# The step sizes of a Mamba layer: softplus as one ScalarE function in place of five functions and sums over three engines

### What is the reference?

```python
x_norm = (x_flat - mu) * jax.lax.rsqrt(var + LN_EPS) * gamma + beta    # 4096 columns of 192 channels
xz = x @ W_in                                    # 192 -> 2 x 384
xr, z = jnp.split(xz, 2, axis=-1)
xc = conv_general_dilated(xr, conv_w, ...)       # 4 taps along the sequence, per channel
xr = jax.nn.silu(xc + conv_b)
dbl = xr @ W_xproj                               # 384 -> 12 + 16 + 16
dt = jax.nn.softplus(dbl[..., :12] @ W_dt + b_dt)
...
def step(h, inp):                                # the scan, in the stage that follows
    dt_t, B_t, C_t, x_t = inp
    h = jnp.exp(dt_t[:, :, None] * A) * h + (dt_t * x_t)[:, :, None] * B_t[:, None, :]
```

### What does the change do?

dt is now written by one ScalarE activation, Softplus, from PSUM with the bias. Abs, Relu, Exp and Ln on ScalarE, 1+x and the sums on GpSimd, the correction and the sums on VectorE and their two buffers are gone. dt times x moves from step T-6 to T-5, the stores of dt from T-7 to T-6, and the pipeline has one step fewer. TensorE's next block of the dt projection now waits for the softplus of the block before last, as it waited for Relu.

```diff
--- before.py
+++ after.py
@@ -100,8 +100,6 @@
         PAD = HALO
 
         DR = 64
-
-        DRAIN = NT - 3
 
         DBL_AT, NORM_AT, CENTRE_AT = 5, 10, 14
         ones = sb("ones_mean", [CH, CH])
@@ -126,8 +124,6 @@
         dbl = sb("dbl", [128, 2, TT])
         part = sb("part", [128, 2, 3, TT], BF16)
         rest = sb("rest", [128, 2, TT])
-        ev = sb("ev", [128, 2, EB, 2, TT])
-        ew = sb("ew", [128, EB, 2, TT])
         dt = sb("dt", [128, 2, 2, EB, TT])
         dtx = sb("dtx", [128, 2, EB, TT])
 
@@ -139,8 +135,7 @@
         s = {k: sem("a_" + k) for k in (
             "weights", "zeroed", "const", "wg", "bias_mm", "bias", "x0", "x1", "x2", "x3", "mean", "centred",
             "squared", "var", "lnv", "rstd", "normed", "proj", "xr", "gate", "halo", "conv_step", "conv",
-            "xs", "xproj", "dbl", "part_step", "parts", "dtproj", "absv", "expv", "onep", "lnw",
-            "relu", "fix", "sum", "dt", "dtx", "sp_go", "pool_go")}
+            "xs", "xproj", "dbl", "part_step", "parts", "dtproj", "dt", "dtx", "sp_go", "pool_go")}
         own = list(s.values())
         s.update(inputs_stored)
 
@@ -187,7 +182,7 @@
             def step(T):
                 if active(T + 1):
                     load(T + 1)
-                c = T - 7
+                c = T - 6
                 if active(c):
                     reach(sp, s["dt"], c, EB, EB)
                     sp.sem_inc(s["sp_go"], 1)
@@ -225,7 +220,7 @@
                     ahead.load(sp, bc_d, row_d, dt_d, dtx_d)
 
             ahead.load_constants(sp)
-            for T in range(NT + 7):
+            for T in range(NT + 6):
                 step(T)
 
         @block.gpsimd
@@ -291,28 +286,11 @@
                 c = T - 2
                 if active(c) or c == NT:
                     edges(c)
-                c = T - 6
-                if active(c) and c < DRAIN:
-                    for e in range(EB):
-
-                        reach(pool, s["lnw"], c, EB, e + 1)
-                        pool.tensor_tensor(ew[:, e], ew[:, e], ev[:, c % 2, e], ALU.subtract).then_inc(s["sum"], 1)
-                        reach(pool, s["sum"], c, EB, e + 1)
-                        pool.tensor_tensor(dt[:, c % 2, :, e, :], ew[:, e], dt[:, c % 2, :, e, :], ALU.add
-                                           ).then_inc(s["dt"], 1)
                 c = T - 5
                 if active(c):
                     split_bc(c)
-                c = T - 5
-                if active(c):
-                    for e in range(EB):
-                        reach(pool, s["expv"], c, EB, e + 1)
-                        reach(pool, s["dt"], c - 1, EB, e + 1)
-                        pool.sem_inc(s["pool_go"], 1)
-                        pool.tensor_scalar(ew[:, e], ev[:, c % 2, e], 1.0, 1.0, ALU.mult, ALU.add
-                                           ).then_inc(s["onep"], 1)
-
-            for T in range(NT + 6):
+
+            for T in range(NT + 5):
                 step(T)
 
         @block.scalar
@@ -335,12 +313,6 @@
                     reach(act, s["var"], c, 1, 1)
                     reach(act, s["rstd"], c, 1, 0)
                     act.activation(lnv[:, :], p_stat[0:CH, :], ACT.Ln, bias=eps[:, 0:1]).then_inc(s["lnv"], 1)
-                c = T - 6
-                if active(c):
-                    for e in range(EB):
-                        reach(act, s["fix"], c, EB, e + 1)
-                        act.activation(ew[:, e], ew[:, e], ACT.Ln).then_inc(s["lnw"], 1)
-
                 c = T - 1
                 if active(c):
                     reach(act, s["lnv"], c, 1, 1)
@@ -351,12 +323,11 @@
                     if active(c):
                         i = (EB * c + e) % 2
                         reach(act, s["dtproj"], c, EB, e + 1)
-                        reach(act, s["sum"], c - 2, EB, e + 1)
-                        act.activation(ev[:, c % 2, e], p_dt[:, i], ACT.Abs, bias=bdt[:, e:e + 1]).then_inc(s["absv"], 1)
                         if e == 0:
                             stored(act, s[f"st_dt{c % 2}"], c, 2, 32)
-                        act.activation(dt[:, c % 2, :, e, :], p_dt[:, i], ACT.Relu, bias=bdt[:, e:e + 1]
-                                       ).then_inc(s["relu"], 1)
+                            reach(act, s["dtx"], c - 2, EB, EB)
+                        act.activation(dt[:, c % 2, :, e, :], p_dt[:, i], ACT.Softplus, bias=bdt[:, e:e + 1]
+                                       ).then_inc(s["dt"], 1)
                     if active(T - 1) and e >= 1:
                         for m in ((0, 1), (2,))[e - 1]:
                             project(T - 1, m)
@@ -365,12 +336,6 @@
                     reach(act, s["centred"], c, 1, 1)
                     reach(act, s["var"], c, 1, 0)
                     act.activation(sq[:, :, :], xt[:, c % XD], ACT.Square).then_inc(s["squared"], 1)
-                c = T - 5
-                if active(c):
-                    for e in range(EB):
-                        reach(act, s["absv"], c, EB, e + 1)
-                        act.activation(ev[:, c % 2, e], ev[:, c % 2, e], ACT.Exp, scale=-1.0).then_inc(s["expv"], 1)
-
                 if active(T - 1):
                     project(T - 1, 3)
                     project(T - 1, 4)
@@ -388,7 +353,7 @@
             act.wait_ge(s["const"], 2)
             act.activation(bias_in[:, :], p_dbl[:, 0:6], ACT.Identity).then_inc(s["bias"], 1)
             act.wait_ge(s["bias"], 1)
-            for T in range(1, NT + 6):
+            for T in range(1, NT + 5):
                 step(T)
 
         @block.vector
@@ -441,16 +406,7 @@
                                           ALU.subtract).then_inc(s["centred"], 1)
                     if active(T - 3):
                         tap(T - 3, n // 6, n % 6)
-                c = T - 6
-                if active(c) and c >= DRAIN:
-
-                    reach(dve, s["dt"], c, EB, 0)
-                    for e in range(EB):
-                        reach(dve, s["lnw"], c, EB, e + 1)
-                        dve.tensor_tensor(ew[:, e], ew[:, e], ev[:, c % 2, e], ALU.subtract).then_inc(s["sum"], 1)
-                        reach(dve, s["sum"], c, EB, e + 1)
-                        dve.tensor_tensor(dt[:, c % 2, :, e, :], ew[:, e], dt[:, c % 2, :, e, :], ALU.add
-                                          ).then_inc(s["dt"], 1)
+                c = T - 5
                 if active(c):
                     for e in range(EB):
                         reach(dve, s["dt"], c, EB, e + 1)
@@ -458,17 +414,10 @@
                             stored(dve, s["st_dtx"], c, 1, 32)
                         dve.tensor_tensor(dtx[:, :, e, :], dt[:, c % 2, :, e, :], xs[:, c % XD, :, e, :], ALU.mult
                                           ).then_inc(s["dtx"], 1)
-                c = T - 5
-                if active(c):
-                    for e in range(EB):
-
-                        reach(dve, s["onep"], c, EB, e + 1)
-                        dve.scalar_tensor_tensor(ev[:, c % 2, e], ew[:, e], 1.0, ev[:, c % 2, e],
-                                                 ALU.subtract, ALU.subtract).then_inc(s["fix"], 1)
 
             step(0)
             weights_times_gamma()
-            for T in range(1, NT + 6):
+            for T in range(1, NT + 5):
                 step(T)
 
         @block.tensor
@@ -500,7 +449,7 @@
             def dt_projection(c, blocks):
                 for e in blocks:
 
-                    reach(pe, s["relu"], c, EB, e - 1)
+                    reach(pe, s["dt"], c, EB, e - 1)
                     for d in range(2):
                         mm = pe.matmul(p_dt[:, (EB * c + e) % 2, d, :], wdt[:, d, e * 128:(e + 1) * 128], dbl[:, c % 2, :],
                                        start=True, stop=True)
```

### Where does the old version spend its time?

One profiled execution on the slowest core, in us unless ns is written; L12 is line 12 of the kernel. 1 busy time (PEld: TensorE's weight loads), 2 busy tenths in 40 slices (PEclk: granted clock), 3 DMA queues, 4 the chain that ended last, 5 costly groups with the idle time before them and its releaser, 6 DMA issues. The chain is left out here.

```text
span 2603.9 us, 31385 instructions; the slowest of 8 cores (2559.8 to 2603.9 us)
## 1 busy us (share of the span) xinstructions
PE 2067.5 (79%) x11878; PEld 1097.4 (42%) x11878; DVE 1899.0 (73%) x1567; ACT 1230.0 (47%) x1947; POOL 1299.7 (50%) x626
## 2 busy tenths in 40 slices
PE   7855325888787888787878584849999999999998
PEld 3322113444444444444444222424433332557776
DVE  2897985999999999999999546963666653124433
ACT  4656565475757575757574110011144545134443
POOL 0298745999999999999999300422200000000000
PEclk9978666999999999999999897976799988589999
DMA  3244389271718161717171469530000000000000
GB/s 72 79 137 155 106 257 171 68 198 48 203 44 205 41 205 45 201 49 197 49 195 33 140 206 173 95 46 0 0 1 1 1 1 1 1 0 7 7 1 13
DMA packets 113764, 224.78 MB, mean 86 GB/s; under 512 B 43744, under 2 KB 48912, under 8 KB 113232
## 3 DMA queue, kind: packets, MB, share of 16 engines
q1 hardware_dynamic: 113616, 222.78, 33.1%
HBM read 151.73 MB, written 71.01 MB: 86 GB/s over the span
## 5 line engine op out<-in xcount | busy, mean ns | idle before, releaser
L765 POOL TENSOR_TENSOR b_hid<-b_hid,b_c_row 128x1024 f32<-128x1024 f32 x240 | 565.7, 2363 | 55.1 <-ACT b_carry L818 34.0
L911 PE MATMUL b_p_op<-b_diag_b,b_dtx_t 128*128 128x128 f32 x3072 | 398.3, 284 | 170.0 <-DVE b_hid L872 161.8
L911 PEld LDWEIGHTS b_p_op<-b_diag_b,b_dtx_t 128*128 128x128 f32 x3072 | 363.6, 194 | 335.0 <-DVE b_hid L872 184.0
L755 POOL TENSOR_TENSOR b_inp<-ahead_room,b_b_row 128x1024 f32<-128x1024 f32 x192 | 454.1, 2365 | 13.1 <-DMA b_b_row<-row_scratch 13.1
L950 PE MATMUL b_p_y<-b_hid,kept_ident 64*64 64x512 f32 x3072 | 374.5, 598 | 7.7 <-POOL b_hid L765 6.8
L872 DVE TENSOR_TENSOR_SCAN b_hid<-b_decay,b_carry,b_p_op 128x1024 f32<-128x1024 f32 x144 | 336.1, 2334 | 3.1 <-PE b_p_op L911 1.5
L872 DVE TENSOR_TENSOR_SCAN b_hid<-b_p_op,b_carry,b_inp 128x1024 f32<-128x1024 f32 x144 | 336.5, 2337 | 0.0
L818 ACT ACTIVATE b_carry<-b_hid 128x1 f32<-128x1 f32 x384 | 76.3, 199 | 342.6 <-DVE b_hid L872 338.9
L1666 DVE TENSOR_REDUCE g_part_max<-g_p_s 128x1 f32<-128x1024 f32 x128 | 155.4, 1221 | 108.6 <-PE g_p_s L1773 107.7
L814 ACT ACTIVATE b_decay<-ahead_room,ahead_a_neg 128x1024 f32<-128x1024 f32 x192 | 217.6, 1134 | 0.0
L1614 ACT ACTIVATE g_prob<-g_p_s 128x1024 f32<-128x1024 f32 x128 | 130.1, 1024 | 173.7 <-PE g_p_s L1801 173.5
(11 more groups left out here) (225 smaller groups left out, 3341.0 us busy)
## 6 DMA issues: line engine op xcount, KB each, us to landing
b_c_row<-row_scratch SPq DMA_DIRECT2D x80, 512.0 KB, 16.7
b_b_row<-row_scratch SPq DMA_DIRECT2D x64, 512.0 KB, 16.8
xs_scratch<-a_xs SPq DMA_DIRECT2D x16, 768.0 KB, 5.9
dt_scratch<-a_dt SPq DMA_DIRECT2D x16, 768.0 KB, 6.3
dtx_scratch<-a_dtx SPq DMA_DIRECT2D x16, 768.0 KB, 7.4
ahead_room<-dt_scratch SPq DMA_DIRECT2D x24, 512.0 KB, 3.6
ahead_room<-dtx_scratch SPq DMA_DIRECT2D x24, 512.0 KB, 3.7
ahead_room<-xs_scratch SPq DMA_DIRECT2D x24, 512.0 KB, 5.5
```

Of the source, the lines that this page charges most:

```text
L755: pool.tensor_tensor(inp[:, turn % NI, :], dtx[:, g % 2, :], b_row[:, i, :], ALU.mult).then_inc(s["input_pool"], 1)
L765: pool.tensor_tensor(h, h, c_row[:, i, :], ALU.mult).then_inc(s["product_pool"], 1)
L911: mm = pe.matmul(p_op[:, u % NS, block_of(b)], dtx_t[:, g % 2, block_of(b)], diag_b[:, k, block_of(b)], start=True, stop=True)
```

### How long did it take before?

| | before |
|---|---|
| time, median of 3 runs | 2596.43 us (2586.92 to 2634.52) |
| profiled execution, its own time | 2605.72 us |
| span of its slowest core (core 3) | 2603.9 us |
| spans of all cores | 2559.8 to 2603.9 us |
| busy over the span: TensorE, VectorE, ScalarE, GpSimd | 79%, 73%, 47%, 50% |
| last store of dt times x issued (end of the first stage) | 385.31 us |
| stores of x, of dt, of dt times x: each | 16 issues of 768 KB, two per tile |
| landing of such a store, median from its issue | 5.9, 6.3, 7.4 us |
| ScalarE's passes over 128 x 1024 of dt: Abs, Relu (from PSUM), Exp, Ln | 1111, 1109, 1051, 1052 ns each |
| a table load of ScalarE | 1283 ns |

### What did the forecast say?

VectorE and GpSimd together were taken to hold up the first stage's steps; 71 us from seven steps plus 18 us from the tail made 89, less some 4 us of store backlog: 85 below 2596, 2511 us, range 2488 to 2548.

### Did it help?

Change in run time: -3.7%.

The kernel takes 2505.09 us, the kernel before 2599.66 us (medians of four runs each): 94.6 us less, a ratio of 0.9626 with a 95% interval of 0.9587 to 0.9664. The profiled execution took 2508.26 us, its slowest core 2506.4 us, against a span of 2603.9 us before.

A forecast was written before the change was run, and what follows sets the result against it.

The forecast's parts named there:

- The main cause, GpSimd's load on VectorE: First stage: removing GpSimd's work also speeds the convolution taps, ten of which take 6.71 us with GpSimd idle, 17.00 us beside its sums.
- Steps with projections, "28.35 us each": First stage, between first and eighth copy: the four steps that still have projections take 28.35 us each after the change.
- The two steps with taps only: First stage, after the steps with projections: an estimated 25 us each; with the last step's 18 us, seven steps take 181 us.
- The tail, "18 us less": From the last copy to the end of the last product: 15 us in place of 33 us, 18 us less.
- the floor of DMA, 17 us a tile: First-stage steps: each tile stores 4.7 MB, at 284 GB/s, so a step can't go below 17 us.
- its backlog: Stores still queued at the scan's start may return some 4 us of the gain.
- ScalarE's tables, "gains a table load a step": First stage: ScalarE gains a 1283 ns table load a step, loses three of its four passes and doesn't bound.
- the rival of a dear function: Softplus costs several microseconds a pass and takes the bound; with the crowded stores 2610 us, no chance of its own given.
- The other rival, that the crowded stores and the scan's loads behind them return nearly all: Around the first stage's end, full DMA returns nearly all; with dear Softplus 2610 us, no chance of its own given.

### Why was the prediction right?

The predicted 2511 us lay 6 us over the measured 2505.1 us, and the direction and the main mechanism held. That it came so close is partly luck: the prediction put 71 us on the seven steps between the first and the last copy of the projected rows and 14 us on the tail behind them (18 less 4 for stores), 85 us in all. Measured on the slowest cores, the steps gave 94.0 us and the tail nothing (0.3 us lost); the two misses, 23 and 14 us, offset each other in part.

- **The main cause, GpSimd's load on VectorE: right.** The prediction said that the change removes what slows the convolution taps and not only VectorE's own instructions. The 192 taps fell from 177.4 to 132.8 us. With GpSimd's removed passes put back as dead work, and nothing else, 67 of the 94 us that the seven steps had lost came back, 64.9 us of it as longer taps, and the kernel's ratio to the one before rose from 0.9626 to 0.9895. With VectorE's removed passes put back alone, 30 us came back. That is the cause of the measured gain: some two thirds the passes of GpSimd, the rest VectorE's own. From the other side, the old kernel with GpSimd's sums moved to VectorE had its taps fall from 177.4 to 131.8 us, and its ratio was 0.9889. How much the removed waits between the engines gave by themselves no run shows; VectorE's idle time in the seven steps fell by 2.9 us only. The Trainium skill, page "SBUF — State Buffer", sections "SBUF: two separate sides" and "Who interferes with whom", says that VectorE and GpSimd share a pair of SBUF ports under an exclusive lock, and that a VectorE operation with two SBUF inputs contends only with a GpSimd operation that reads SBUF. The runs agree with that rule: the two-input taps took 1024 ns on the mean with GpSimd's tensor passes put back, which read SBUF, and 757 ns with memsets in their place, which read none.
- **Steps with projections, "28.35 us each": too high.** The four took 102.0 us, 25.5 each, not 113.4. The step taken as the measure, the first of the kernel before, already held 5.2 us of the correction and 2.6 us of waiting for GpSimd's 1+x, against 3.5 us of the product that moved in. The two steps with taps only took 40.4 us where 50 were put, the last 16.1 where 18 were. So the seven steps lost 94 us and not 71.
- **The tail, "18 us less": this step failed.** The prediction measured from the last copy of the projected rows to the end of the last product (dt times x) and put 15 us there; the product did end 15.0 us behind the copy (262.01 to 277.01). But the scan waits for stores to land, and began 21.5 us after the product, where it had been 2.9 us before. From the last copy to the scan it is 36.5 us, and was 36.2: nothing gained. The DMA engines were 96% busy there, with 10.03 MB to carry, and the stores of the projected rows, for which the scan waits, now stand behind the last tile's dt and dt times x in the order of issue: they were issued at 289.09 us and landed 9.1 us later, as the scan began. In the kernel before they went out ahead of those, 15 us before the scan began. With a second buffer for dt times x the product ended 7 us sooner and the scan started no sooner. Which of the two, full engines or order, sets the tail stays open. The prediction had seen the floor of DMA, 17 us a tile, and its backlog, but put it at 4 us, and it didn't ask in which order the stores go out. The wait grew by 18.6 us. The floor itself didn't hold step by step: the last step took 16.1 us.
- **ScalarE's tables, "gains a table load a step": wrong, without weight.** The first stage had 37 loads of 1283 ns and has 36: Softplus brought eight, and the nine ahead of the removed Exp (four) and Ln (five) passes went. Softplus costs 1113 ns a pass, as the passes it replaced, so the rival of a dear function fell. ScalarE had 155.6 us of work in the seven steps and has 97.0; it bounds neither kernel.
- **The other rival, that the crowded stores and the scan's loads behind them return nearly all: it came true for the stores only.** Their late landing is the 18.6 us above. The scan's first loads didn't hold it up longer: VectorE's first recurrence of the scan came 9.1 us behind its first instruction of that stage (298.55 to 307.68), where it had been 13.6 us (388.16 to 401.79).

### What carries over to other kernels?

An elementwise pass on GpSimd isn't free because GpSimd is idle: look at the duration of the same VectorE instruction in stretches with and without GpSimd at work, and price the pass with what it adds to all of them. If that shows, even moving the pass to a VectorE that is 91% busy can win (1.1% here, half of it from waits that went too), and doing it in the activation that reads PSUM anyway wins more. When a pipeline that stores to HBM gets faster, count the bytes of its last steps against the rate of the full DMA engines, and take as its end the landing of the stores for which the next stage waits, not the last product. When a change moves stores by a step, look at what they now stand ahead of.

### What did the runs show of the hardware?

- GpSimd waits for VectorE as well. In the changed kernel a copy of 128 x 9 elements at a tile's edge took 5.78 us, from 119.40 to 125.18 us. VectorE ran two-input taps and then the three products dt times x until 125.10 us. The copy's twin, right after it, took 0.20 us (timeline of GpSimd, changed kernel):

```profile
...
119.40 5.78 POOL L248 TENSOR_SCALAR ahead_room<-ahead_room 128x9 f32<-128x9 f32 x1 [9.18 <-ACT ahead_room L302]
125.14 0.20 POOL L259 TENSOR_SCALAR ahead_room<-ahead_room 128x9 f32<-128x9 f32 x1
...
```

- The tap with one input tile, a tile times a scalar, suffers most: 2.07 us for five while GpSimd is idle, 10.4 us for five beside its tensor passes, five times as long. Memsets on GpSimd stretch it too, from 479 to 903 ns on the mean. The tap with two input tiles went from 6.70 to 17.00 us for ten beside tensor passes, and memsets didn't stretch it (757 ns on the mean).
- TensorE's granted clock over the seven steps rose from 0.76 to 0.90, between its levels of 1.2 and 2.4 GHz, with TensorE busy 77% of the time in place of 54%; the same 288 matmuls took 122.5 us in place of 135.6.
